# Scan stage of a hybrid kernel: dt's sum, the gate and the C parts off VectorE, batch 0 first through the norm, loads in another order

### What does this kernel compute?

```python
xz = x @ W_in + b_in                       # x is already layer-normed; 256 channels
x_gate = x @ W_gate + b_gate
act = silu(causal_conv4(xz) + conv_b)      # depthwise, 4 taps
delta = softplus(act @ W_delta + b_delta)
Bm, Cm = act @ W_B, act @ W_C              # 16 states each
A = -exp(A_log)
# for each of 512 positions, per channel d and state n:
h = exp(delta[d] * A[d, n]) * h + delta[d] * act[d] * Bm[n]
y = sum_n h[d, n] * Cm[n] + act[d] * D_skip[d]
x = x0 + (y * silu(x_gate)) @ W_out + b_out
```

### Which lines change?

- VectorE no longer sums dt, no longer copies two of the three bf16 parts of B and C, and no longer applies the gate (but for the last batch). GpSimd sums dt at step 13 and applies the gate at step 3; softplus is put together as relu plus ln(1 + exp(-|v|)), with relu and abs read straight from PSUM by ScalarE.
- The three parts are laid out anew: GpSimd subtracts twice instead of three times, ScalarE rounds the remainder once more, and the matrix that picks a row of C is half as wide.
- ScalarE reads the projections of the next batch one step earlier from step 6 on, and the silu stands at step 8.
- The output matmuls stand at steps 11 and 12 instead of 7, the residual at step 14 instead of 8.
- At the start the input comes in five parts, and batch 0 goes through norm, transpose and preparation before the other batches are normed. The diagonals of the convolution are made by ScalarE instead of VectorE, and VectorE copies the other batches' transposes. The small weights load in the order of their use, the experts' gate and up weights behind the rows of B of batches 0 and 1, and the second of the two clearings of sorted_x before the last batch's rows.

The diff, cut to its core:

```diff
+    X_PARTS = ((0, 1), (1, 2), (2, 4), (4, 6), (6, 8))
...
         act_x = gact[:, :, J:, :]
         gate = gact[:, :, 0:J, :]
         dt = tmp("dt", [P, 2, J, L])
         u = tmp("u", [P, 2, J, L])
         bc_f = tmp("bc_f", [3 * 2 * NS, L])
-        bc_r = tmp("bc_r", [3 * 2 * NS, L])
-        bc_p2 = tmp("bc_p2", [3 * 2 * NS, L], bf16)
-        bc_r2 = tmp("bc_r2", [3 * 2 * NS, L])
+        bc_r = tmp("bc_r", [2 * 2 * NS, L])
         bc3 = tmp("bc3", [3 * 2 * NS, 2, L], bf16)
         dbu = tmp("dbu", [P, 2, J, L])
         h = tmp("h", [P, 2, J, L])
...
-            for c in range(4):
-                sp.dma_start(X[:, ts(c, T // 4), :], xv[:, ts(c, T // 4), :]).then_inc(s_x[c], 16)
+            def x_part(c):
+                first, last = X_PARTS[c]
+                sp.dma_start(X[:, TB * first:TB * last, :], xv[:, TB * first:TB * last, :]).then_inc(s_x[c], 16)
 
...
+            col = lambda v: v.rearrange("(j p) -> p j", p=P)
+            x_part(0)
+            for dst, src in [
+                (w_in_sb[:, :], w_in), (conv_w_sb[:, :, :], conv_w.rearrange("(j p) a k -> p j (a k)", p=P)),
+                (b_in_sb[:, :], col(b_in)), (conv_b_sb[:, :], col(conv_b)),
+            ]:
+                sp.dma_start(dst, src).then_inc(s_w, 16)
+            for c in range(1, len(X_PARTS)):
+                x_part(c)
...
+            assert len(loads) == 14
+            for dst, src in loads:
+                sp.dma_start(dst, src).then_inc(s_w2, 16)
...
-                    (wg_sb[:, :, :], ffn_gate), (wu_sb[:, :, :], ffn_up),
...
+            def clear_sorted(c):
+                sp.dma_start(sorted_x[c].rearrange("(n p) d -> p n d", p=P),
+                             zeros[:, None, :].to_broadcast([P, NB, D])).then_inc(s_z[c], 16)
+
+            sp.wait_ge(s_cst, 4)
+            clear_sorted(0)
...
-                    for b in range(2):
-                        ssm_rows(b, b)
+                    ssm_rows(0, 0)
+                    sp.dma_start(wg_sb[:, :, :], ffn_gate).then_inc(s_wf, 16)
+                    ssm_rows(1, 1)
+                    sp.dma_start(wu_sb[:, :, :], ffn_up).then_inc(s_wf, 16)
...
                     ssm_rows(B - 2, 0)
+                    clear_sorted(1)
...
+            pool.wait_ge(s_xn, 1)
+            nc.gpsimd.memset(pick[:, :, :], 0.0).then_inc(s_cst, 1)
 
...
             def ssm_split_bc(b, p, k):
 
                 if k == 0:
                     pool.wait_ge(s_bc, b + 1)
-                    nc.gpsimd.tensor_tensor(bc_r[:, :], bc_f[:, :], bc3[:, p, :], ALU.subtract).then_inc(s_bcs, 1)
-                elif k == 1:
-
-                    if not (isinstance(b, int) and b == 0):
-                        pool.wait_ge(s_bc3, b)
-                    nc.gpsimd.tensor_tensor(bc_p2[:, :], bc_f[:, :], bc3[:, p, :], ALU.subtract).then_inc(s_bcs, 1)
+                    nc.gpsimd.tensor_tensor(bc_r[:, :], bc_f[0:64, :], bc3[0:64, p, :], ALU.subtract).then_inc(s_bcs, 1)
                 else:
-                    pool.wait_ge(s_bcs, 3 * b + 2)
-                    nc.gpsimd.tensor_tensor(bc_r2[:, :], bc_r[:, :], bc_p2[:, :], ALU.subtract).then_inc(s_bcs, 1)
+                    pool.wait_ge(s_bc2, b + 1)
+                    nc.gpsimd.tensor_tensor(bc3[0:32, p, :], bc_r[0:32, :], bc3[0:32, p, :], ALU.subtract).then_inc(s_bc3, 1)
+
+            def ssm_dt(b, p):
+
+                pool.wait_ge(s_soft, 2 * b + 2)
+                if not (isinstance(b, int) and b < 2):
+
+                    pool.wait_ge(s_da, 2 * NS * (b - 1))
+                nc.gpsimd.tensor_tensor(dt[:, p, :, :], pre_dt[:, :, :], soft[:, :, :], ALU.add).then_inc(s_dt, 1)
+
+            def ssm_gate(b, p):
+
+                pool.wait_ge(s_yd, b + 1)
+                nc.gpsimd.tensor_tensor(gated[:, :, :], gated[:, :, :], gate[:, p, :, :], ALU.mult).then_inc(s_gt, 1)
 
...
                     nc.gpsimd.tensor_tensor(dbu[:, n % 2, :, :], u[:, p, :, :],
                                             b_sb[:, n % (2 * QUAD), None, :].to_broadcast([P, J, L]),
                                             ALU.mult).then_inc(s_dbu, 1)
+                    if not first and n == 3:
+                        ssm_gate(b - 1, 1 - p)
                     if not last and n == 10:
                         ssm_split_bc(b + 1, 1 - p, 0)
+                    if not last and n == 12:
                         ssm_split_bc(b + 1, 1 - p, 1)
-                    if not last and n == 11:
-                        ssm_split_bc(b + 1, 1 - p, 2)
-                    if not last and n == NS - 1:
+                    if not last and n == 13:
+                        ssm_dt(b + 1, 1 - p)
+                    if not last and n == 14:
                         ssm_u(b + 1, 1 - p)
                     if n in along:
...
 
+                    if k == 7:
+                        ssm_bc_rest(b, p)
                     if k == 7 and not (isinstance(b, int) and b == 0):
                         act.wait_ge(s_dt, b)
-                    nc.scalar.activation(pre_dt[:, k - 7, :], ps[:, :], ACT.Identity,
+                    nc.scalar.activation(pre_dt[:, k - 7, :], ps[:, :], ACT.Relu, bias=b_delta_sb[:, k - 7:k - 6])
+                    nc.scalar.activation(soft[:, k - 7, :], ps[:, :], ACT.Abs,
                                          bias=b_delta_sb[:, k - 7:k - 6]).then_inc(s_unita, 1)
+
+            def ssm_bc_rest(b, p):
+
+                act.wait_ge(s_bcs, b + 1)
+                nc.scalar.activation(bc3[0:64, p, :], bc_r[:, :], ACT.Copy).then_inc(s_bc2, 1)
 
             def ssm_silu(b, p):
                 act.wait_ge(s_unita, 9 * b + 6)
@@ -808,22 +841,62 @@
 
                 if k == 0:
                     act.wait_ge(s_unita, 9 * b + 9)
-                    nc.scalar.activation(soft[:, :, :], pre_dt[:, :, :], ACT.Abs).then_inc(s_soft, 1)
-                elif k == 1:
-                    act.wait_ge(s_soft, 3 * b + 1)
                     nc.scalar.activation(soft[:, :, :], soft[:, :, :], ACT.Exp, scale=-1.0).then_inc(s_soft, 1)
                 else:
-                    act.wait_ge(s_soft, 3 * b + 2)
+                    act.wait_ge(s_soft, 2 * b + 1)
                     nc.scalar.activation(soft[:, :, :], soft[:, :, :], ACT.Ln, bias=1.0).then_inc(s_soft, 1)
 
+            def ssm_start():
+
+                act.wait_ge(s_var, 1)
+                act.wait_ge(s_cst, 2)
+                nc.scalar.activation(std[:, 0:TB], mv[:, 0:TB, 1], ACT.Sqrt, bias=eps_col[:, :]).then_inc(s_std, 1)
+                act.wait_ge(s_w, 16 * 4)
+                act.wait_ge(s_cst, 3)
+                for j in range(J):
+                    for t in range(KC):
+                        nc.scalar.activation(conv_diag[:, j, t, :], ident[:, :], ACT.Copy,
+                                             scale=conv_w_sb[:, j, t:t + 1]).then_inc(s_diag, 1)
+                act.wait_ge(s_xt, 1)
+                nc.scalar.activation(xnT[:, 0:L], bank[0][:, :], ACT.Copy).then_inc(s_xnT, B)
+
+                def first_read(at, out, ps, bias):
+                    act.wait_ge(s_unit, at)
+                    nc.scalar.activation(out, ps, ACT.Identity, bias=bias).then_inc(s_unita, 1)
+
+                for k in range(J):
+                    first_read(k + 1, xz[:, 0, k, PAD:], bank_pre[k][:, :], b_in_sb[:, k:k + 1])
+                first_read(3, lin[:, J, :], bank_pre[0][:, :], conv_b_sb[:, 0:1])
+                act.wait_ge(s_var, 2)
+                nc.scalar.activation(std[:, TB:], mv[:, TB:, 1], ACT.Sqrt, bias=eps_col[:, :]).then_inc(s_std, 1)
+                nc.scalar.preload_act_table_set("silu_and_others")
+                first_read(4, lin[:, J + 1, :], bank_pre[1][:, :], conv_b_sb[:, 1:2])
+                act.wait_ge(s_unita, 4)
+                nc.scalar.activation(gact[:, 0, J:, :], lin[:, J:, :], ACT.Silu).then_inc(s_silx, 1)
+                act.wait_ge(s_w2, 16 * 14)
+                for k in range(J):
+                    first_read(5 + k, lin[:, k, :], bank[4 + k][:, :], b_gate_sb[:, k:k + 1])
+                act.wait_ge(s_unita, 6)
+                nc.scalar.activation(gact[:, 0, 0:J, :], lin[:, 0:J, :], ACT.Silu).then_inc(s_silu, 1)
+                nc.scalar.preload_act_table_set("natural_log_exp_and_others")
+                nc.scalar.activation(a_exp[:, :, :], a_log_sb[:, :, :], ACT.Exp).then_inc(s_aneg, 1)
+                act.wait_ge(s_aneg, 1)
+                nc.scalar.mul(a_neg[:, :, :], a_exp[:, :, :], -1.0).then_inc(s_aneg, 1)
+                act.wait_ge(s_aneg, 2)
+                for k in range(6, 9):
+                    ssm_read(0, 0, k)
+                ssm_soft(0, 0)
+                ssm_soft(0, 1)
+
             def ssm_prepare(b, p, n):
 
-                for k in {3: (0, 1), 4: (2,), 5: (3,), 7: (4,), 9: (5,), 11: (6,), 12: (7,), 13: (8,)}.get(n, ()):
+                for k in {3: (0, 1), 4: (2,), 5: (3,), 6: (4,), 8: (5,), 10: (6,), 11: (7,), 12: (8,)}.get(n, ()):
                     ssm_read(b, p, k)
-                if n == 9:
```

(197 more changed lines are left out.)

63 lines of the change are left out of this document (17 added, 46 removed).

### What did one profiled run look like?

How to read it: one execution, slowest core, us unless ns; L and a number is a source line. 1 busy time by engine, 2 the same in 40 slices (tenths; PEclk the granted TensorE clock), 3 DMA queues, 4 the chain that set the end, 5 groups by cost and what they waited for, 6 DMA issues and landing times. The chain is left out here.

```text
span 1925.4 us, 25706 instructions
## 1 busy us (share of the span) xinstructions
PE 1558.0 (81%) x7892; PEld 803.9 (42%) x7917; DVE 1110.8 (58%) x1732; ACT 744.1 (39%) x1159; POOL 673.7 (35%) x473
## 2 busy tenths in 40 slices
PE   4768878878856579979979879889887887999990
PEld 2323323323323256656633324333432444665660
DVE  5688988988987535325356554564565443432341
ACT  3555445445532134435423324324323133443440
POOL 3665665565553803560052101110110060235006
PEclk9789989989977889989988979998998788999995
DMA  8211111111111112231322202202202012122113
GB/s 253 88 66 45 66 67 44 65 66 47 63 49 44 59 53 59 63 88 44 82 53 53 51 1 51 46 7 50 51 15 37 1 40 73 54 67 74 44 41 85
DMA packets 105195, 111.19 MB, mean 58 GB/s; under 512 B 17810, under 2 KB 96148, under 8 KB 100500
## 3 DMA queue, kind: packets, MB, share of 16 engines
q1 hardware_dynamic: 96916, 93.22, 17.0%
q0 software_dynamic: 8192, 16.79, 3.1%
HBM read 77.19 MB, written 32.37 MB: 57 GB/s over the span
## 5 line engine op out<-in xcount | busy, mean ns | idle before, releaser
L619 POOL TENSOR_TENSOR dbu<-u,wd_sb 128x1024 f32<-128x1024 f32 x128 | 301.0, 2354 | 163.0 <-DVE h L1624 161.0
L1122 PE MATMUL score<-hc,ident 128*128 128x512 f32 x512 | 287.0, 689 | 5.6 <-DVE gated L1603 5.6
L1766 DVE TENSOR_TENSOR hid<-sg,score 128x512 f32<-128x512 f32 x156 | 107.2, 687 | 301.9 <-PE score L1179 291.2
L1624 DVE TENSOR_TENSOR_SCAN h<-bank,dbu 128x512 f32<-128x512 f32 x176 | 208.8, 1209 | 41.0 <-POOL dbu L619 35.8
L1889 DVE RECIPROCAL otn<-bank 128x512 f32<-128x512 f32 x32 | 107.4, 3358 | 198.6 <-PE bank L1425 198.6
L841 ACT ACTIVATE bank<-dt,a_neg 128x512 f32<-128x512 f32 x176 | 120.9, 688 | 238.6 <-DVE h L1624 237.3
L1196 PEld LDWEIGHTS bank<-wd_sb,hidT 128*128 128x128 f32 x1248 | 153.0, 193 | 47.9 <-issue 47.6
L673 POOL DMA_INDIRECT xnT<-sorted_y,row x96 | 91.2, 950 | 228.0 <-DMA sorted_y<-y_sb 200.1
L1179 PE MATMUL bank<-wg_sb,xgT 128*128 x312 | 168.2, 622 | 2.5 <-ACT xgT L858 2.5
L1196 PE MATMUL bank<-wd_sb,hidT 128*128 x1248 | 166.7, 277 | 3.3 <-ACT hidT L872 3.3
L1179 PE MATMUL score<-wu_sb,xgT 128*128 x312 | 164.2, 608 | 0.0
(11 more groups left out here) (205 smaller groups left out, 2391.5 us busy)
## 6 DMA issues: line engine op xcount, KB each, us to landing
wd_sb<-b_rows SPq DMA_DIRECT2D x32, 1024.0 KB, 4.7
xg<-sorted_x SPq DMA_DIRECT2D x156, 64.0 KB
sorted_y<-y_sb SPq DMA_DIRECT2D x156, 64.0 KB
qk_parts<-qk_p SPq DMA_DIRECT2D x8, 768.0 KB, 3.7
qs<-qk_parts SPq DMA_DIRECT2D x96, 64.0 KB
ks<-qk_parts SPq DMA_DIRECT2D x96, 64.0 KB
sorted_x<-zeros SPq DMA_DIRECT2D x2, 2496.0 KB, 24.2
wd_sb<-in_L_ffn_Wdown_dram SPq DMA_DIRECT2D x2, 2048.0 KB, 8.0
```

The costliest lines, as they stand in the source:

```text
L619: nc.gpsimd.tensor_tensor(dbu[:, n % 2, :, :], u[:, p, :, :], b_sb[:, n % (2 * QUAD), None, :].to_broadcast([P, J, L]), ALU.mult).then_inc ...
L1122: mm = nc.tensor.matmul(bank_y[j][:, :], ident[:, :], hc[:, q, j, :], start=(n == 0), stop=(n == NS - 1))
L1624: vec.tensor_tensor_scan(h[:, n % 2, j, :], decay[(J * n + j) % DECAYS][:, :], dbu[:, n % 2, j, :], 0.0, ALU.mult, ALU.add).then_inc(s_h, 1)
L1766: vec.tensor_tensor(hid[:, p, :], sg[:, p, :], bank[2 + p][:, :], ALU.mult).then_inc(s_hd, 1)
```

### What were the times without the change?

| | before |
|---|---|
| time, median of 3 runs | 1916.42 us (1910.38 to 1927.8) |
| profiled execution, its time | 1927.25 us |
| profiled execution, its span | 1925.4 us |
| TensorE matmul busy | 1558.0 us (81%) |
| VectorE busy | 1110.8 us (58%) |
| ScalarE busy | 744.1 us (39%) |
| GpSimd busy | 673.7 us (35%) |
| TensorE's mean granted clock | 0.893 of full speed |
| first sum for dt to the eighth, over 7 batches | 60.1 to 550.0 us |

### Did it help?

Run time went down by 3.3%.

The kernel after takes 1858.32 us (median of 5 runs, 1849.28 to 1862.29), the kernel before beside it 1921.2 us. The ratio is 0.9674 with a 95% interval of 0.9628 to 0.972: faster, by 62.9 us between the medians. The profiled executions lie further apart than that, since single executions scatter: 1927.25 us with a span of 1925.4 before, 1849.28 us with a span of 1847.5 after.

What follows compares the result with a forecast made beforehand. VectorE was taken to set the scan stage's pace, busy 61.06 of 70 us per batch. Start 16 plus batches 70 made 86 us, less 6 for TensorE: 1,836 us, 8 times in 10 between 1,812 and 1,874.

Steps and rivals of the forecast that it cites:

- the start: Up to the first scan: batch 0 first through the norm brings it from 66.42 to 50 us, 16 us less.
- six middle batches: Scan stage: each middle batch 10 us shorter net (5.2 + 7.8 - 3), 60 us for six.
- 6 for TensorE: Taken off the sum of 86 us: 6 us that the denser steps lose to TensorE, busy 55.12 of 70 us.
- the first and last batch: Ends of the scan stage: these two batches together gain 10 us.
- VectorE's work: Per batch: dt's sum, the copy of C parts and the gate leave VectorE for GpSimd and ScalarE, 5.2 us less.
- The two waits: Per batch: 3.41 us before the residual and 4.36 us for dbu both go, some 7.8 us.
- New waits: Per batch: 3 us of hold-ups taken off the gain, 2 us from GpSimd and 1 us from ScalarE.
- GpSimd's part: Near the batch's end: dt, u and dbu close together on GpSimd hold a scan up by 2 us.
- ScalarE's silu and its table loads: In the batch: silu and its table loads on ScalarE hold a scan up by 1 us.
- The slower end: Scans wait for GpSimd's longer chain, TensorE lags at lower clock: 15 us more in seven batches, 1,940 us; slower by over 1%: 0.03.

### Why was the prediction right, and where its steps were off?

**The outcome and its cause.** Forecast were 1,836 us, between 1,812 and 1,874, and faster with 0.94; measured were 1858.32 us. The direction and the range hold; the likeliest value was 22 us too low. The gain is 57.6 us in the scan stage by the two traces, up to the last residual, and 62.9 us between the medians. It has two main sources: the first scan starts 23.2 us earlier, and a middle batch takes 66.29 us instead of 71.36, since VectorE has 5.6 us less work and two waits of 7.8 us together are gone, against 8.2 us of new waits.

Set beside the traces, the forecast's 80 us are 16 for the start, 54 for six middle batches (60 less 6 for TensorE) and 10 for the first and last; the traces give 23.2, 31.6 and 2.8. So the start gave 7 us more and the first and last batch 7 us less than forecast. That these two cancel is luck. What is missing lies in the middle batches: 22 us by the traces, while the gain between the medians is 17 us short of the 80.

**The start was predicted at 16 us less and gave 23.2.** The forecast counted batch 0 going first through the norm, and put the first scan at 50 us. With only the expert weights and the second clearing put back to the front it came at 51.91 us, against 43.20 with all of the change: GpSimd waited 11.75 us for the rows of B behind these transfers. So moving the loads is worth 8.7 us, for which the forecast had no term. It had none either for the half-wide matrix that picks a row of C. With the old order of start and loads under the changed batches the first scan came at 60.95 us, 5.5 us ahead of the kernel before: GpSimd's masking of the wide matrix (11.82 us) had run beside the first eight instructions with which VectorE scales the input in the norm, and these took 7.99 us, but 2.15 us once the half-wide matrix was done before them. The new order takes the norm of batch 0 out of the masking's way too, so these shares don't simply add, and what the order alone is worth was not measured.

**VectorE's work was predicted at 5.2 us less per batch.** With a small cast that the forecast left out it is 5.6 us; VectorE's busy time per batch fell from 62.4 to 57.1 us. Moving this work alone made a batch without a turn of the loop 2.3 us shorter, and changed the mean period only from 71.36 to 71.25 us: it counts in full only where the other waits go as well.

**The two waits, 7.8 us per batch, were predicted to go, and went.** Moving only the output matmuls and the residual took away the 3.41 us before the residual and left 4.34 us for dbu, at a period of 68.8 us. With only VectorE's work moved 3.23 us of this second wait were left. It is gone in the kernels that have ScalarE's earlier reads as well, as the forecast had it; by elimination the reads take it away, and they were not tried alone.

**New waits were predicted at 3 us per batch and came to 8.2.** This is the step that was off most, and it makes what is missing in the middle batches. Over five batches of the kernel after VectorE waits, per batch, 5.3 us for decays from ScalarE, 1.3 us for dbu, 1.4 us at the turn of its loop and 0.2 us for TensorE. With them the sum closes: 5.6 of work and 7.8 of waits gone, 8.2 of new waits, is 5.2 us net; measured 5.07.

- GpSimd's part was put at 2 us and is 1.3 us.
- ScalarE's silu and its table loads were put at 1 us. TensorE's late convolution in front of them was left out: at step 8 ScalarE stood 2.17 us before the read in front of the silu. The scans then waited 3.21 us. Behind that TensorE, idle for 2.84 us, ran 4 us at 0.62 of its full clock, so that softplus was later still; this fall of the clock came in three of five batches and made each 1.6 us longer (65.3 against 63.7 us). With this read and the silu one step later and nothing else changed, the wait was 0.97 us, the granted clock there was 1.00, the mean period fell from 66.29 to 63.12 us, and the kernel took 1837.06 us, 21 us less.
- The turn of the loop had no term, as VectorE didn't wait there in the kernel before. After the change it waits 2.8 us at a turn and 0.8 us one scan later, with dbu and both decays there. With the loops written out these waits are gone, and the scan stage ends 6.3 us earlier by the trace, too little to show in the medians (1857.48 and 1858.32 us).
- The 6 us for what the denser steps lose to TensorE were taken off the whole. The traces show the fall of the clock in their place, and it stands behind ScalarE's late decay; it is inside the 8.2 us.

**First and last batch were predicted at 10 us together and gave 2.8.** From the first scan to the finish of batch 0 the gain is 1.9 us: the waits for decays and dbu are in batch 0 as well, 7.8 us in all, against 5.2 us of waits before. From the finish of batch 5 to the last residual it is 7.2 us, of which 6.3 belong to the sixth middle batch and 0.9 to the last, where VectorE keeps the gate and has no next batch to prepare.

**The slower end did not come.** The forecast's strongest way to it was a longer GpSimd chain with TensorE behind at its lower clock, 15 us more per batch. GpSimd's longer chain costs 1.3 us per batch, and the lower clock 1.6 us in three of five. With the old start and loads, the changed batches still gave 1888.35 us.

### What carries over to other kernels?

Where engines pass work on in a fixed order of steps, moving work off the busiest one pays only as far as the other waits of the same step let it: here 5.6 us per batch alone were worth 2.3 us in a plain batch and 0.1 us in the mean, and together with two waits 5.1 us. For each long block of an in-order engine (here read, table load, silu, table load, 5.2 us) ask what stands in front of it and which buffered work runs out behind it; place it after the work that others need next, and never behind a read whose producer is late. Keep transfers that nothing early needs out of the queue in front of the first small ones that everything waits for. Look at what GpSimd does beside VectorE's first instructions: halving a constant that it builds there was worth 5.8 us of the norm.

### What did the runs show of the hardware that was not expected?

**A loop turn can cost VectorE 2.5 to 5 us, or nothing.** In the kernel before, and with only the output matmuls and the residual moved, VectorE doesn't wait at the turn. In the five kernels with its work moved and the loops kept it waits 2.5 to 5.0 us there, for nothing that the profile shows. In the 4 us of such a wait in the kernel after (369 to 373 us), the second instruction queue is at work (packets and MB):

```profile
q14 instruction: 2, 0.02, 1.0%
```

Over the whole run that queue brings 40 packets in the kernel after, 30 in the kernel before and in the one with only the output matmuls and residual moved, 33 with the loops written out. In the kernel before it brings none between 266 and 554 us, where both turns lie. But it also brings packets at times when nothing waits (one between 300 and 340 us in the kernel after), so a packet alone is no sign of a wait. The Trainium skill, "Runtime: NRT & Kernel Launch", section "Instruction fetch mechanics", says that a taken branch whose target isn't in the current window of the instruction memory forces a fetch by DMA before execution goes on; the packets beside the wait and its absence without a loop agree with that. Why VectorE's shorter program meets it and the longer one doesn't was not tried.

**VectorE beside GpSimd.** In the start of the kernel before, the first eight instructions that scale the input in the norm took 7.99 us beside GpSimd's masking of the wide matrix. With the matrix half as wide and masked before them, the same eight took 2.15 us. The sum for dt with both inputs in SBUF took VectorE 1.23 us in the start of the kernel before, with GpSimd idle, and 2.48 us in every later batch, beside GpSimd's dbu. In the start of the kernel after the norm's last four instructions on VectorE fell on GpSimd's dt, u and dbu and took 7.59 us instead of 1.10:

```profile
31.26 1.10 DVE L1707 TENSOR_SCALAR xn<-X,mv,rstd 128x128 f32<-128x128 f32 x4
...
32.88 7.59 DVE L1707 TENSOR_SCALAR xn<-X,mv,rstd 128x128 f32<-128x128 f32 x4
```

The Trainium skill, "SBUF — State Buffer", section "Who interferes with whom", says that instructions of VectorE with two inputs in SBUF contend with those of GpSimd that read SBUF, and that in the two-port modes, which copies and tensor_scalar can enter, the engine that issues first has the shared pair of ports for its whole instruction while the other is blocked; these durations agree. ScalarE's first decay waits for the copies behind this norm until 42.41 us, so the start still has this in it; no run took it away.
